# Attention kernel: output product in rounded parts, a new order within the step, query and key biases moved to GpSimd

## The diff under test

The attention's result is evicted by ScalarE into a rounded high part, and VectorE subtracts to get the low part, behind the maxima of heads 0 and 1. The output weights are split in the same way once. The output product becomes three rounded products and moves from the end of the step to the place between side jobs 1 and 2, and the four heads are turned behind side job 2. ScalarE evicts q and k of a pair together without biases, and GpSimd adds them in place. In VectorE's order, the low part of x moves to the head of step 3, the final sum y to the end of step 2, and the copy of head 0 behind the normalisation. The pipeline ends one step earlier.

```diff
-START, LAST = -4, 2 * STEPS - 1
+START, LAST = -4, 2 * STEPS - 2
...
+        wo_parts = [sb("wo_hi", [P, PAIRS, E], F32R), sb("wo_lo", [P, PAIRS, E], F32R)]
...
-        attnT = sb("attnT", [P, 2, PAIRS_PER, TOKENS])
+        attnT_hi = sb("attnT_hi", [P, 2, PAIRS_PER * TOKENS], F32R)
+        attnT_lo = sb("attnT_lo", [P, 2, PAIRS_PER * TOKENS], F32R)
...
-        side_free = {"xT": xnT_hi_done, "qk": qk_ready, "v": v_ready, "mix_rk": relu_done, "mix_v": gated_done}
+        side_free = {"xT": xnT_hi_done, "qk": qk_copied, "v": v_ready, "mix_rk": relu_done, "mix_v": gated_done}
...
+            def bias_pair(s, i):
+                if not s.has_job(i):
+                    return
+                p = JOBS[s.t][i][1]
+                wait(pool, qk_copied, s.job(i))
+                both = qk[:, p, :].rearrange("p (n c) -> p n c", n=2)
+                pool.tensor_tensor(both, both, bias[:, 0:2, p:p + 1].to_broadcast([P, 2, TOKENS]),
+                                   ALU.add).then_inc(qk_ready, 1)
+
             def step_work(s):
                 norm_head(s.back(1), 3)
-                if s.t == 1 and s.batch(1):
-                    wait(pool, mean_done, s.count(1, 2))
-                    pool.tensor_tensor(var_eps[:], mean_var[:, :, 1], eps[:], ALU.add).then_inc(var_done, 1)
-                    wait(pool, var_done, s.count(1, 2))
-                    wait(pool, xn_done, s.count(1, 1))
-                    pool.tensor_tensor(rstd[:], var_eps[:], rsqrt_exp[:], ALU.pow).then_inc(rstd_done, 1)
                 if s.t == 2 and s.batch():
                     wait(pool, relu_done, s.count(1, 1))
                     pool.tensor_tensor(k_act[:], k_relu[:], k_relu[:], ALU.mult).then_inc(k_act_done, 1)
...
                     wait(pool, mix_done, s.count(1, 1))
                     pool.tensor_tensor(x_step[:], xnT[:, 1:], xnT[:, 0:TOKENS],
                                        ALU.subtract).then_inc(step_done, 1)
+                if s.number() == -1:
+                    pool.wait_ge(small_in, 16 * SMALL_LOADS)
+                bias_pair(s, 0)
+                if s.t == 1 and s.batch(1):
+                    wait(pool, mean_done, s.count(1, 2))
+                    pool.tensor_tensor(var_eps[:], mean_var[:, :, 1], eps[:], ALU.add).then_inc(var_done, 1)
+                    wait(pool, var_done, s.count(1, 2))
+                    wait(pool, xn_done, s.count(1, 1))
+                    pool.tensor_tensor(rstd[:], var_eps[:], rsqrt_exp[:], ALU.pow).then_inc(rstd_done, 1)
                 norm_head(s, 1)
+                bias_pair(s, 1)
                 if s.number() == -1:
                     split_weights(len(CHUNKS) - 1)
+                if s.number() == 0:
+                    pool.wait_ge(wo_hi_done, 1)
+                    pool.tensor_tensor(wo_parts[1][:], wo[:], wo_parts[0][:].bitcast(F32),
+                                       ALU.subtract).then_inc(wo_split, 1)
...
-            def split_product(out, weights, acts):
+            def split_product(out, weights, acts, first=True, last=True):
                 parts = ((0, 0), (0, 1), (1, 0))
                 for n, (a, b) in enumerate(parts):
-                    mm = pe.matmul(out, weights[a], acts[b], start=(n == 0), stop=(n == len(parts) - 1))
+                    mm = pe.matmul(out, weights[a], acts[b], start=first and n == 0,
+                                   stop=last and n == len(parts) - 1)
                 return mm
 
             def side_work(s, i):
...
             def out_work(s):
                 u = s.back(3)
                 if u.batch():
-                    wait(pe, attnT_done, u.groups())
+                    wait(pe, attnT_split, u.groups())
+                    if u.number() is not None and u.number() == 0:
+                        pe.wait_ge(wo_split, 1)
                     if u.t == 0:
                         wait(pe, y_done, u.count(1, 0))
                         if u.number() == 0:
                             pe.wait_ge(bo_done, 1)
                     for j in range(PAIRS_PER):
-                        mm = pe.matmul(ps_out[:, 0:TOKENS], wo[:, PAIRS_PER * u.t + j, :], attnT[:, u.t % 2, j, :],
-                                       start=(u.t == 0 and j == 0), stop=(u.t == STEPS - 1 and j == PAIRS_PER - 1))
+                        pair = PAIRS_PER * u.t + j
+                        cols = slice(j * TOKENS, (j + 1) * TOKENS)
+                        mm = split_product(ps_out[:, 0:TOKENS], [w[:, pair, :] for w in wo_parts],
+                                           [a[:, u.t % 2, cols] for a in (attnT_hi, attnT_lo)],
+                                           first=pair == 0, last=pair == PAIRS - 1)
                     if u.t == STEPS - 1:
                         mm.then_inc(out_done, 1)
 
...
                     for k in (DVE_HEADS[-1], ACT_HEADS[-1]):
                         wait(pe, copied(k), u.copies(k))
                     wait(pe, v_ready, u.groups())
-                    wait(pe, attnT_done, u.back(1).groups())
+                    wait(pe, attnT_split, u.back(1).groups())
                     for j in range(PAIRS_PER):
                         first = j * TOKENS
                         for b, (queries, cols) in enumerate(((slice(first, first + TOKENS), slice(0, TOKENS)),
...
                         score_pair(s, j)
                 side_work(s, 0)
                 side_work(s, 1)
-                turn_head(s, 0)
-                turn_head(s, 1)
+                out_work(s)
                 side_work(s, 2)
-                turn_head(s, 2)
-                turn_head(s, 3)
+                for k in range(GROUP):
+                    turn_head(s, k)
                 side_work(s, 3)
                 if s.number() == 1:
                     pe.wait_ge(weights_in, 16 * WEIGHT_LOADS)
...
                         mm = pe.matmul(ps_out[:, 0:1], wo[:, p, :], bias[:, 2, p:p + 1],
                                        start=(p == 0), stop=(p == PAIRS - 1))
                     mm.then_inc(v_bias_done, 1)
-                out_work(s)
                 pv_work(s)
 
             run(pe, step_work)
...
                 out = ps_side[i % 2]
                 wait(act, side_done[kind], s.job(i)) if kind != "mix_v" else None
                 if kind == "qk":
-                    p = what[0]
-                    for n, cols in enumerate((slice(0, TOKENS), slice(TOKENS, 2 * TOKENS))):
-                        last = act.activation(qk[:, p, cols], out[:, cols], ACT.Identity, bias=bias[:, n, p:p + 1])
-                    last.then_inc(qk_ready, 1)
+                    act.copy(qk[:, what[0], :], out[:]).then_inc(qk_copied, 1)
                 elif kind == "v":
...
-                    act.copy(attnT[:, u.t % 2, :, :], ps_attn[:]).then_inc(attnT_done, 1)
+                    act.copy(attnT_hi[:, u.t % 2, :], ps_attn[:]).then_inc(attnT_hi_done, 1)
                 exp_head(s, 0)
                 side_work(s, 0)
                 exp_head(s, 1)
                 side_work(s, 1)
                 exp_head(s, 2)
+                side_work(s, 2)
                 copy_head(s, 1)
-                side_work(s, 2)
                 exp_head(s, 3)
                 side_work(s, 3)
                 if s.number() == START:
...
                     act.wait_ge(small_in, 16 * SMALL_LOADS)
                 if s.number() == -2:
                     upper_weights(1)
+                if s.number() == 0:
+                    act.wait_ge(weights_in, 16 * WEIGHT_LOADS)
+                    act.copy(wo_parts[0][:], wo[:]).then_inc(wo_hi_done, 1)
 
             run(act, step_work)
 
...
                     wait(dve, turned, u.heads(k))
                     wait(dve, pv_done, u.back(2).groups())
                     dve.tensor_copy(probsT[:, u.t % 2, k, :], ps_head[k][:, 0:CAUSAL]).then_inc(probsT_dve, 1)
+
+            def split_attn(s):
+                u = s.back(3)
+                if u.batch():
+                    wait(dve, attnT_hi_done, u.groups())
+                    dve.tensor_tensor(attnT_lo[:, u.t % 2, :], ps_attn[:], attnT_hi[:, u.t % 2, :].bitcast(F32),
+                                      ALU.subtract).then_inc(attnT_split, 1)
 
             def mix_work(s):
                 if s.t == 0 and s.batch(-1):
...
                     for b in range(QB):
                         last = dve.bn_aggr(mean_var[:, b, :], stats[:, b, :])
                     last.then_inc(mean_done, 1)
-                if s.t == 3 and s.batch(-1):
-                    wait(dve, out_done, s.count(1, 0))
-                    wait(dve, residue_done, s.count(1, 0))
-                    wait(dve, y_free, s.count(16, 0))
-                    dve.scalar_tensor_tensor(out=y[:], in0=ps_out[:, 0:TOKENS], scalar=bo_all[:, 0:1],
-                                             in1=rest[:], op0=ALU.add, op1=ALU.add).then_inc(y_done, 1)
+
+            def split_x(s):
+                if s.t == 3 and s.batch(1):
+                    wait(dve, xnT_hi_done, s.count(1, 2))
```

(28 more changed lines are left out.)

## The program it belongs to

```python
def _L0_attn_ref(x, qkv_w, qkv_b, out_w, out_b):   # x (16, 256, 128), normalised
    H, D = 16, 64
    qkv = jnp.einsum('bse,ehd->bshd', x, qkv_w) + qkv_b
    q, k, v = jnp.split(qkv, 3, axis=-1)
    logits = jnp.einsum('bqhd,bkhd->bhqk', q, k)
    logits = logits / jnp.sqrt(jnp.asarray(q.shape[-1], logits.dtype))
    mask = jnp.tril(jnp.ones((q.shape[1], q.shape[1]), dtype=jnp.bool_))
    logits = jnp.where(mask, logits, _large_negative_number(logits.dtype))
    probs = jax.nn.softmax(logits, axis=-1)
    attn = jnp.einsum('bhqk,bkhd->bqhd', probs, v)
    return jnp.einsum('bqhd,hde->bqe', attn, out_w) + out_b
...
xn = _layernorm(x, axis=-1)
x = x + _L0_attn_ref(xn, ...) + _L0_ffn_ref(xn, ...)   # ffn: sigmoid(xr W_r) * (relu(xk W_k)^2 W_v)
```

## Where the time went without the edit

| what | before |
|---|---|
| time, median of 3 runs | 534.6 us (533.61 to 535.98) |
| the profiled execution's own time | 531.62 us |
| its span | 529.8 us |
| busy: TensorE (PE) / VectorE (DVE) / ScalarE (ACT) / GpSimd (POOL) | 518.7 / 380.9 / 434.8 / 164.5 us |
| q and k eviction, L489, 128x256, mean of one | 460 ns |
| v eviction, L494, 128x512, mean of one | 591 ns |
| one step's scores: first product, and the side job behind them | at 320.28 us, at 321.79 us |

### Profiler output for the unedited kernel

The page is one execution under the profiler, slowest core; times in us unless marked ns, Lnnn a source line. Parts: engine busy times, 40 slices in busy tenths (PEclk is TensorE's granted clock), DMA queues, the critical chain, the costliest instruction groups (busy, mean ns, idle before and its releaser), DMA issues.

```text
span 529.8 us, 16208 instructions
## 1 busy us (share of the span) xinstructions
PE 518.7 (98%) x4388; PEld 438.5 (83%) x4388; DVE 380.9 (72%) x2199; ACT 434.8 (82%) x1543; POOL 164.5 (31%) x339
## 2 busy tenths in 40 slices
PE   6999999999999999999999999999999999999996
PEld 5888888888888888888888888888888888888874
DVE  3877686786777677686786777777686776877772
ACT  4988887888888888887888888888887988888981
POOL 5432333233242232333232232232323332333231
PEclk9999999999999999999999999999999999999999
DMA  6000010100100000000000000000000000000000
GB/s 204 12 1 2 2 30 0 30 0 0 30 0 30 0 14 16 0 30 0 30 0 0 30 0 30 0 9 20 0 30 0 30 0 0 30 0 20 4 11 20
DMA packets 11455, 8.78 MB, mean 17 GB/s; under 512 B 1456, under 2 KB 11056, under 8 KB 11440
## 3 DMA queue, kind: packets, MB, share of 16 engines
q1 hardware_dynamic: 10864, 8.59, 5.4%
q10 hardware_dynamic: 576, 0.01, 0.1%
HBM read 6.50 MB, written 2.10 MB: 16 GB/s over the span
## 4 chain that ended last, share of the span: by engine, by line
PE 92%; ACT 2%; DVE 2%; issue 1%; DMA 1%; POOL 0%; ACTq 0%; POOLq 0%; DVEq 0%
PE ps_side L340 28%; PE ps_head L395 17%; PE ps_attn L439 17%; PE ps_head L409 15%; PE ps_out L421 10%; PE ps_side L378 2%; PE ps_side L382 1%; PE ps_side L379 1%; DMA bo<-out_b 1%; ACT probs L514 1%; PE ps_side L354 1%; ACT qk L489 1%; DVE scores L564 1%; PE ps_out L459 0%; POOL probs L305 0%
## 5 line engine op out<-in xcount | busy, mean ns | idle before, releaser
L514 ACT ACTIVATE probs<-scores,neg_top 128x128 f32<-128x128 f32 (+1 forms) x512 | 229.5, 454 | 66.2 <-DVE neg_top L564 66.2
L305 POOL TENSOR_TENSOR probs<-probs,inv_total 128x128 f32<-128x128 f32 (+1 forms) x256 | 124.5, 507 | 324.7 <-DVE inv_total L574 324.5
L564 DVE CUSTOM_DVE_ANT_0 scores<-ps_head,mask 128x128 f32<-128x128 f32 (+1 forms) x512 | 153.1, 354 | 71.4 <-issue 71.3
L409 PE MATMUL ps_head<-ident,probs 128*128 128x128 f32 x768 | 104.9, 272 | 0.7 <-POOL probs L305 0.4
L489 ACT ACTIVATE qk<-ps_side,bias 128x256 f32<-128x256 f32 x256 | 104.6, 460 | 0.9 <-PE ps_side L340 0.9
L590 DVE COPY probsT<-ps_head 128x384 f32<-128x384 f32 x192 | 99.9, 548 | 6.7 <-PE ps_head L409 5.0
L395 PE MATMUL ps_head<-qk 64*128 64x256 f32 (+1 forms) x1024 | 101.1, 337 | 0.2 <-ACT qk L489 0.2
L514 ACT ACTIVATION_READ_ACCUMULATOR probs<-scores,neg_top 128x1 f32 x512 | 100.7, 197 | 0.0
L439 PE MATMUL ps_attn<-probsT,v 128*64 128x256 f32 (+1 forms) x1024 | 97.3, 332 | 0.0
L395 PEld LDWEIGHTS ps_head<-qk 64*128 64x128 f32 x1024 | 83.2, 187 | 16.8 <-issue 10.4
L439 PEld LDWEIGHTS ps_attn<-probsT,v 128*64 128x64 f32 x1024 | 63.4, 136 | 39.6 <-DVE probsT L590 15.3
(11 more groups left out here) (72 smaller groups left out, 685.2 us busy)
## 6 DMA issues: line engine op xcount, KB each, us to landing
x_in<-x SPq DMA_DIRECT2D x16, 128.0 KB, 2.2
x_res<-xT SPq DMA_DIRECT2D x16, 128.0 KB, 2.3
outT<-y SPq DMA_DIRECT2D x16, 128.0 KB, 1.8
wqkv<-qkv_w SPq DMA_DIRECT2D x2, 384.0 KB, 5.0
wqkv<-qkv_w SPq DMA_DIRECT2D x1, 768.0 KB, 7.7
wo<-out_w SPq DMA_DIRECT2D x1, 512.0 KB, 7.9
mix_wr<-w_r SPq DMA_DIRECT2D x1, 64.0 KB, 6.6
mix_wk<-w_k SPq DMA_DIRECT2D x1, 64.0 KB, 6.3
```

Source lines behind the costliest of these rows:

```text
L305: last = pool.tensor_tensor(block_probs, block_probs, inv_total[:, k, b:b + 1].to_broadcast([P, width]), ALU.mult)
L409: mm = pe.transpose(ps_head[k][:, cols], probs[:, u.t % 2, k, cols], ident[:])
L514: last = act.activation(probs[:, s.t % 2, k, cols], scores[:, k, cols], ACT.Exp, bias=neg_top[:, k, b:b + 1], scale=-1.0, accum_out=total[ ...
L564: last = dve.tensor_tensor_reduce(scores[:, k, cols], ps_head[k][:, cols], mask[:, cols], -D ** -0.5, HIGHEST, ALU.add, ALU.min, neg_top[: ...
```

## A guess before measuring

TensorE was taken to bound the kernel; 0.25 us and 0.08 us, together 0.33 us in each of 64 steps, gain about 21 us, less 3 to 4 us allowed for losses. Forecast 517 us, range 509 to 529 us.

## On the chip

Change in run time: -1.2%.

| | before | after |
|---|---|---|
| time, median | 535.11 us (4 runs, 533.61 to 535.98) | 528.81 us (4 runs, 526.9 to 529.28) |
| ratio | | 0.9878, 95% interval 0.9844 to 0.9913 |
| the profiled execution's own time, its span | 531.62 us, 529.8 us | 529.16 us, 527.3 us |

The account below looks back on a forecast made before the run.

Parts of the forecast that it names:

- The output product costs 0.25 us less per step: On TensorE, six rounded products replace two float32 products of 256 columns: about 0.71 us instead of 0.96 us per step.
- One changeover from float32 to rounded products goes in every step, 0.08 us each: On TensorE, the first rounded product after float32 work is followed after 0.20 us, not 0.12 us; one such change goes per step.
- Slack for the low part and for the second biases is thin but there: Low part comes about 2.9 us into the step, needed at 3.0 us; second bias addition ends 7.5 us into 7.9 us.
- ScalarE's relief of 0.23 us per pair: On ScalarE, two activations of 460 ns go and one copy of 591 ns comes, losing about 0.23 us per pair.
- 3 to 4 us for short waits, for splitting the output weights once, and for the longer tail: Allowance for the whole run: 3 to 4 us for thin-slack waits, the one-time output weights' split and the longer tail.
- The strongest way to a slower kernel: Queued low part and biases hold TensorE 0.5 us each step, above the 0.33 us gained: about 546 us; chance of slower 0.07.

## Looking back

### Why the prediction was wrong: most of the steady gain came, and the start took much of it back

**What the outcome came from.** The steady batches became 1.03 us shorter each (31.91 to 30.88 us), and the start gave most of that back: the second batch began 10.1 us later (50.37 us against 40.25 us) and the tail took 2.4 us longer (21.13 us against 18.69 us). These are profiled executions, and that of the kernel before took 531.6 us where its median is 535.1 us; by the medians, 535.1 and 528.8 us, less was lost. The forecast was 21 us gained in the steps and 3 to 4 us lost; the steps gave 16 x 1.03 = 16.5 us, so by the medians about 16.5 - 6.3 = 10.2 us were lost at the two ends (an estimate from the batch of the traces).

The cause of the late start was shown by mending it: with the biases of the first two pairs added by ScalarE, GpSimd's last weight split free of them and the first low part of x taken earlier, and nothing altered from step 0 on, the kernel took 522.5 us. Its ratio to the kernel before is 0.9771 (0.9755 to 0.9788), against 0.9878 (0.9844 to 0.9913) for the change as made; the difference of 1.07% is 5.7 us. Its second batch began at 43.0 us, and by its median the loss at the two ends is 16.5 - 12.2 = 4.3 us, near the 3 to 4 us of the forecast (steps are numbered from the first batch on, four to a batch: step 0 opens the first batch and step 4 the second).

**The output product costs 0.25 us less per step: right.** It took 0.71 us where it had taken 0.96 us.

**One changeover from float32 to rounded products goes in every step, 0.08 us each: right for two steps of four.** Step 3 of a batch has none, and it gained 0.18 us (7.20 to 7.02 us); the others gained 0.29, 0.31 and 0.24 us. In step 2 the twelve transposes in a row took 1.31 us where two sets of six had taken 0.57 + 0.70 us. In step 0 the low part came just after the products of q and k ended, and the first output product was followed after 0.23 us instead of 0.12 us, so that step has as many changeovers as before. Its gain beyond the output product came from a wait that went: six transposes and the next product of v had taken 0.79 us, as that product stood behind ScalarE's two activations for q and k, and twelve transposes now take 1.23 us where the two sets had taken 0.62 + 0.79 us. Together 1.03 us per batch against the forecast 1.32 us: over 16 batches 4.6 us of the 21 us were missing. What the rest of this shortfall is was not taken apart.

**Slack for the low part and for the second biases is thin but there: right for three steps of four.** The low part was forecast 2.9 us into the step. It was there after 2.9 us in steps 1, 2 and 3 of a batch, and after 3.0 us in step 0, just too late. The second bias addition, forecast to end 7.5 us into the step, ended in step 0 after the first score product of the next step had begun (305.76 against 305.60 us); but only the second pair of heads reads it, and nothing waited. The view of waits of the kernel after (total us, times, longest) has four waits of products for biases, all before 27 us, and four for the low part, all in the tail.

```profile
PE ps_out L363 <- DVE attnT_lo L623: 5.6, 4, 1.4
...
PE ps_head L419 <- POOL qk L321: 4.2, 4, 1.9
```

**ScalarE's relief of 0.23 us per pair: right in size.** It does not follow from the two terms given (2 x 460 - 591 = 329 ns); the busy time went from 104.6 to 72.6 us over 128 pairs, 0.25 us each, as the two activations had overlapped.

**The step that failed: "3 to 4 us for short waits, for splitting the output weights once, and for the longer tail".** The profiled executions show 10.1 + 2.4 = 12.5 us, of which 2.1 us are a load that landed later in that execution, which two other runs of nearly the same start do not show (x rounded at 8.7 and 8.8 us instead of 10.45 us); by the medians it is the 10.2 us above. The gain in the steps, 4.6 us short, is the smaller miss. The allowance looked at the added work and not at the order of an in-order engine in the pipeline's filling, where the first items wait for data that in the steady state is long there:

- GpSimd waited 3.9 us for the first q and k, with the split of the last weights (5.8 us) queued behind the two additions; the next biases were queued behind the split. The scores of step 1 began at 24.2 us instead of 17.5 us, 2.1 us of that by the later load and 1.1 us because VectorE took the first low part of x behind three low parts of weights.
- The late split then ran beside VectorE. Two normalising instructions took 2.17 us together, against 0.55 us with the mended start. With the output weights' subtraction of 2.35 us placed beside two such instructions, in another run, they took 2.95 us instead of 0.81 us. The Trainium skill gives a reason in its page "SBUF — State Buffer", section "Who interferes with whom": VectorE and GpSimd share one pair of ports, and of two instructions that need it the one that starts first holds it until it is done. The trace agrees with that as far as durations go: GpSimd's subtraction beside them took 1.45 us, against 1.29 us elsewhere.
- TensorE, busy for 1.87 of 4 us between 20 and 24 us, was granted 0.72 of its clock in the next 4 us and 0.50 (the lower level, 1.2 GHz) in the 4 us behind them. Eight score products and the eighteen behind them took 1.65 + 4.14 us there, against 0.92 + 2.55 us with the mended start, at the upper level: 2.3 us. The two levels are those that the Trainium skill names in "TensorE: Matmul & The Clock Gate", section "What's actually happening"; this trace shows both.
- In the tail the output product waits for two engines in a row, ScalarE's rounding (0.59 us) and VectorE's subtraction (0.69 us), with little else to do: four waits, 5.6 us in all, where the kernel before had two of 0.7 us.

**What the biases on GpSimd are worth.** With the biases back on ScalarE and the rest of the change kept, the batch stayed at 30.87 us and the kernel took 523.8 us (ratio 0.9820). With this part alone added to the kernel before, the batch fell from 31.91 to 31.42 us, the second batch began 7.5 us later and the kernel took 530.2 us (0.9944). So moving the biases gains about 0.5 us per batch in the old order and nothing beside the new one, while its cost in the start stays. The prediction gave that part no steady gain, which is right for the whole change, and no cost in the start, which is wrong.

**The strongest way to a slower kernel** was that late biases and low parts hold TensorE in every step. Biases did so in the first two steps and low parts in the tail, and nowhere for 0.5 us in between.

**What stays open.** Putting the weight split in front of the first biases, without relieving GpSimd of them, gave 526.8 us and the same ratio as the change itself (0.9877): the two jobs only changed places. With the biases on ScalarE throughout and the first low part of x taken earlier the kernel took 523.3 us (0.9789, 0.9773 to 0.9806), which overlaps the 0.9820 (0.9801 to 0.9838) without that order. So the share of each of the three mended things was not settled. Splitting the output weights two steps later gave 524.0 us, no gain over 522.5 us. Even with the mended start the second batch began 2.8 us later than in the kernel before. Its trace shows two things there that no run isolates: the first products of q and k stood 0.21 us apart, not 0.12 us, with the sixteen scores behind them in 2.78 us instead of 1.65 us, and TensorE waited 1.16 us for a bias in step 1.

### What to carry to other kernels

Price a new job on an in-order engine twice: in a steady step, and in the pipeline's first steps, where its input is late and one-time work may be queued behind it. Here 128 additions of 1.04 us cost nothing once the pipeline ran, and the first few cost several microseconds. When two changes free the same wait, try each alone: the second may bring nothing and still have its cost.

### What was not expected of the hardware

- VectorE's normalisation of x slowed down beside GpSimd in the steady batches too. Between 60 and 500 us one instruction of it (128x128) went from 344 to 735 ns on average with the additions on GpSimd and took 334 ns in the changed kernel with the biases on ScalarE. It cost no time, as both kernels have the same batch.
- An addition of a bias that is broadcast along 512 columns took GpSimd 1043 ns; a subtraction of two full operands of that size took 1292 ns. The forecast had used the latter.
- Plain float32 transposes stood 1.31 us / 12 = 0.11 us apart, nearly the spacing of rounded products of twice as many columns (0.12 us).
